# Turning two weight matrices in other stages, and the product with Ws for one tile in eight instead of four

### Which function is being tuned?

```python
# third layer, for each of 8 heads h
Wx = x @ Ws[h] + Wb[h]
s = leaky_relu(Wx[dst] @ a_w[h, :64] + Wx[src] @ a_w[h, 64:] + a_b[h], 0.2)
alpha = segment_softmax(s, dst, n)
out_h = segment_sum(alpha[:, None] * Wx[src], dst, n)
# fourth layer
agg = segment_sum(x[src], dst, n) / max(deg, 1)
x = layernorm(x + relu(x @ W_self.T + agg @ W_neigh.T + b))
```

### What was edited?

The turning of W_self moves from "scores" into "sums2", and that of W_neigh from "scores" into "sums3". In both, the weight's load is issued at tile 4, and its four blocks are turned at tiles 20, 23, 26 and 29, each with a copy on ACT and a subtraction on DVE one and two tiles on. In "sums3" DVE and ACT have their tiles written out instead of looped. "heads" makes the product with Ws for tiles 0, 8, 16, ... (10 of 79, before 20), and "scores" for the other 69 (before 59), of which BY_DVE is now 59 (before 53).

```diff
-def segment_sums(nc, c, name, table, sums, weights=None):
+def segment_sums(nc, c, name, table, sums, w, W, weights=None):
...
+        w.use(st, st.ps("p_w"))
+
+        def turning(t, lag):
+
+            return [k for k in range(KC) if t == 20 + 3 * k + lag]
...
-                over_tiles(act, NET, R, (0, spread_same))
+                for t in range(NET):
+                    spread_same(t, t % R)
+                    for k in turning(t, 1):
+                        w.copy(act, k)
...
-                if weights is None:
-                    over_tiles(dve, NET, R, (0, evacuate))
-                    return
                 for t in range(NET):
+                    for k in turning(t, 2):
+                        w.rest(dve, k)
+                    if weights is None:
+                        evacuate(t, t % R)
+                        continue
...
+                    for k in turning(t, 0):
+                        w.turn(pe, k)
...
                 def store(t, s):
+                    if isinstance(t, int) and t == 4:
+                        w.load(sp, W)
...
                 def store_out(t, s):
-                    if s % 4 == 0:
-                        wait(sp, out_made, t + 4)
+                    if s == 0:
+                        wait(sp, out_made, t + 8)
...
                 def rest(t, s):
-                    if s % 4 == 0:
-                        wait(dve, xT.hi_made, t + 4)
+                    if s == 0:
+                        wait(dve, xT.hi_made, t + 8)
...
                 def evacuate(t, s):
-                    if s % 4 == 0:
-                        wait(dve, product, t + 4)
-                        wait(dve, out_stored, 4 * t)
+                    if s == 0:
+                        wait(dve, product, t + 8)
+                        wait(dve, out_stored, 2 * t)
...
                 def multiply(t, s):
-                    if s % 4 == 0:
-                        wait(pe, xT.made, t + 4)
+                    if s == 0:
+                        wait(pe, xT.made, t + 8)
                         wait(pe, out_made, t)
...
-def edge_softmax(nc, c, uv, weights, turned_weights, x2, wx, head_weights):
+def edge_softmax(nc, c, uv, weights, x2, wx, head_weights):
...
-        tiles = [t for t in range(NT) if t % 4]
-        BY_DVE, EARLY = 53, 60
+
+        tiles = [t for t in range(NT) if t % 8]
+        BY_DVE, EARLY = 59, 60
...
-                for w, _ in turned_weights:
-                    w.turn(pe)
                 softmax = softmax_on_pe(pe)
```

More of the change, by code:

```diff
@@ L1122, in _ @@
                         evacuate(t - 1, (t - 1) % R)
-                evacuate(NET - 1, (NET - 1) % R)
+                if weights is not None:
+                    evacuate(NET - 1, (NET - 1) % R)
             @block.tensor
@@ L2103, in _ @@
                         sp.wait_ge(stored[s], 16 * len(range(s, NT, 2)))
-                sp.wait_ge(out_stored, 16 * len(range(0, NT, 4)))
+                sp.wait_ge(out_stored, 16 * len(range(0, NT, 8)))
             @block.gpsimd
@@ L2139, in rest @@
                 def rest(t, s):
-                    if s % 4 == 0:
-                        wait(dve, xT.hi_made, t + 4)
+                    if s == 0:
+                        wait(dve, xT.hi_made, t + 8)
                         wait(dve, product, t)
-                        rest_of_blocks(nc, xT.lo[0][:, :, :], p_turn[0], xT.hi[0][:, :, :]).then_inc(xT.made, 4)
+                        rest_of_blocks(nc, xT.lo[0][:, :, :], p_turn[0], xT.hi[0][:, :, :]).then_inc(xT.made, 8)
                 def scale_y(t, s):
@@ L2164, in evacuate @@
                 def evacuate(t, s):
-                    if s % 4 == 0:
-                        wait(dve, product, t + 4)
-                        wait(dve, out_stored, 4 * t)
-                        nc.vector.tensor_tensor(out[:, :], p_out[:, :], bias[:, :], ALU.add).then_inc(out_made, 4)
+                    if s == 0:
+                        wait(dve, product, t + 8)
+                        wait(dve, out_stored, 2 * t)
+                        nc.vector.tensor_tensor(out[:, :], p_out[:, :], bias[:, :], ALU.add).then_inc(out_made, 8)
                 over_tiles(dve, NT, 8, (6, evacuate_uv), (7, evacuate), (1, add), (1, norm_sums),
@@ L2189, in copy_turned @@
                         .then_inc(xf_made, 1)
-                    if s % 4 == 0:
+                    if s == 0:
                         wait(act, product, t)
-                        copy_blocks(nc, xT.hi[0][:, :, :], p_turn[0]).then_inc(xT.hi_made, 4)
+                        copy_blocks(nc, xT.hi[0][:, :, :], p_turn[0]).then_inc(xT.hi_made, 8)
                 over_tiles(act, NT, 8, (2, lambda t, s: norm.root(act, t, s % 4)), (4, copy_turned), (3, norm_scale))
@@ L2208, in turn @@
                     wait(pe, xf_made, t - 1)
-                    if s % 4 == 2:
-                        wait(pe, xT.made, t + 2)
+                    if s == 2:
+                        wait(pe, xT.made, t + 6)
                     turn_blocks(nc, c, p_turn[s % 2], res[s % 2]).then_inc(turned, 1)
@@ L2221, in multiply @@
                 def multiply(t, s):
-                    if s % 4 == 0:
-                        wait(pe, xT.made, t + 4)
+                    if s == 0:
+                        wait(pe, xT.made, t + 8)
                         wait(pe, out_made, t)
-                        multiply_halves(nc, p_out[:, :], xT, 0, range(KC), w_halves, range(KC)).then_inc(product, 4)
+                        multiply_halves(nc, p_out[:, :], xT, 0, range(KC), w_halves, range(KC)).then_inc(product, 8)
                 over_tiles(pe, NT, 8, (4, turn), (5, multiply_uv), (5, multiply))
@@ L2246, in load, with turn, copy @@
         sp.dma_start(self.w_in[:, :, :], W.rearrange("(k p) n -> p k n", p=P)).then_inc(self.landed, 16)
-    def turn(self, pe):
+    def turn(self, pe, k):
         pe.wait_ge(self.landed, 16)
[L2251 to L2262, removed]
+        wait(pe, self.made, k)
+        for m in range(KC):
+            ins = self.nc.tensor.transpose(self.bank[:, m * P:(m + 1) * P], self.w_in[:, m, k * P:(k + 1) * P],
+                                           self.ident[:, :])
+        ins.then_inc(self.turned, 1)
+    def copy(self, act, k):
+        act.wait_ge(self.turned, k + 1)
+        self.nc.scalar.copy(self.hi[0][:, k, :], self.bank[:, :]).then_inc(self.hi_made, 1)
     def rest(self, dve, k):
@@ L2277, in edge_softmax @@
         gathered = [st.slots(st.dma_sem, f"gathered{part_of}_", 2) for part_of in ("early", "late")]
-        p_w = st.ps("p_w")
-        for w, _ in turned_weights:
-            w.use(st, p_w)
-        tiles = [t for t in range(NT) if t % 4]
-        BY_DVE, EARLY = 53, 60
+        tiles = [t for t in range(NT) if t % 8]
+        BY_DVE, EARLY = 59, 60
         xt, out = st.slots(st.sb, "xt", 4, [P, D]), st.slots(st.sb, "out", 4, [P, D])
@@ L2365, in _ @@
             def _(sp):
-                for w, W in turned_weights:
-                    w.load(sp, W)
                 for n in range(len(tiles) + 3):
@@ L2403, in _ @@
             def _(act):
-                for w, _ in turned_weights:
-                    w.copy(act)
                 softmax = softmax_on_act(act)
@@ L2461, in _ @@
                 V.tensor_tensor(bias_rows[32:TOKENS, :], bias[32:TOKENS, :], bias_rows[32:TOKENS, :], ALU.subtract)
-                for w, _ in turned_weights:
-                    for k in range(KC):
-                        w.rest(dve, k)
                 dve.wait_ge(keys_turned, 1)
@@ L2832, in build @@
             with nc.sbuf_tensor("weights", [P, GROUPS * GT, HEADS], F32) as weights:
-                edge_softmax(nc, c, uv, weights, [(w_self, ins["L3_gnn_W_self"]), (w_neigh, ins["L3_gnn_W_neigh"])],
-                             x2, wx, head_weights)
-                segment_sums(nc, c, "sums2", wx, sums[2], weights)
+                edge_softmax(nc, c, uv, weights, x2, wx, head_weights)
+                segment_sums(nc, c, "sums2", wx, sums[2], w_self, ins["L3_gnn_W_self"], weights)
             combine(nc, c, x2, sums[2], w_self, ins["L3_gnn_b"], x3, from_x3)
-            segment_sums(nc, c, "sums3", x3, sums[3])
+            segment_sums(nc, c, "sums3", x3, sums[3], w_neigh, ins["L3_gnn_W_neigh"])
             last_layer(nc, c, x3, from_x3, sums[3], w_neigh, out)
```

### Where does the old version spend its time?

How to read it: one execution, slowest core, us unless ns; L and a number is a source line. 1 busy time by engine, 2 the same in 40 slices (tenths; PEclk the granted TensorE clock), 3 DMA queues, 4 the chain that set the end, 5 groups by cost and what they waited for, 6 DMA issues and landing times. The chain is left out here.

```text
span 3729.8 us, 60985 instructions
## 1 busy us (share of the span) xinstructions
PE 3313.5 (89%) x15219; PEld 2486.9 (67%) x15219; DVE 2653.2 (71%) x5916; ACT 1389.2 (37%) x3126; POOL 1972.6 (53%) x2280
## 2 busy tenths in 40 slices
PE   7999999969999799999687998688797779976998
PEld 6888888846666577777524887677685247742776
DVE  5445433359999599999823998899346868843998
ACT  1111111139998466666543111455212122221222
POOL 0233310047666499999764775333575667754332
PEclk9999999979999899999898999677798989998999
DMA  4333344345554544444296766677454979988998
GB/s 143 123 112 114 113 118 164 133 148 160 162 162 138 166 150 139 146 143 141 94 303 230 216 218 186 198 254 253 124 169 130 354 256 308 315 287 284 291 297 260
DMA packets 410462, 718.10 MB, mean 193 GB/s; under 512 B 111390, under 2 KB 113997, under 8 KB 410333
## 3 DMA queue, kind: packets, MB, share of 16 engines
q1 hardware_dynamic: 344044, 524.77, 42.8%
q0 software_dynamic: 66288, 191.78, 16.8%
HBM read 421.49 MB, written 294.76 MB: 192 GB/s over the span
## 5 line engine op out<-in xcount | busy, mean ns | idle before, releaser
L549 DVE TENSOR_TENSOR sort_res<-sort_p_out,sort_bias 128x512 f32<-128x512 f32 x158 | 108.9, 689 | 266.9 <-PE sort_p_out L280 173.6
L267 PE MATMUL sort_p_out<-sort_w_hi,sort_xT_hi 128*128 128x512 f32 x632 | 247.1, 391 | 0.0
L267 PE MATMUL sort_p_out<-sort_w_lo,sort_xT_hi 128*128 128x512 f32 x632 | 247.1, 391 | 0.0
L2112 POOL TENSOR_TENSOR heads_xt<-heads_xt,heads_shift_row 128x512 f32<-128x512 f32 x79 | 104.4, 1324 | 187.1 <-DMA heads_xt<-x 162.8
L267 PE MATMUL sort_p_out<-sort_w_hi,sort_xT_lo 128*128 128x512 f32 x632 | 182.9, 412 | 0.0
L1109 DVE COPY sums_res<-sums_p_sum 128x512 f32<-128x512 f32 x158 | 108.2, 690 | 91.1 <-DMA sums<-sums_res 61.6
L730 ACT COPY sort_oht<-sort_p_turned 79x125 f32<-79x125 f32 x80 | 20.9, 261 | 338.1 <-PE sort_p_tile L661 338.1
L782 POOL CAST sort_pos_i<-sort_rank 125x1 int32 (+1 forms) x80 | 17.2, 215 | 244.2 <-DVE sort_rank L538 222.0
L295 ACT CAST conv_aT_hi<-conv_p_agg 128x512 fp32r<-128x512 f32 x79 | 46.4, 587 | 253.8 <-PE conv_p_agg L306 253.8
L267 PEld LDWEIGHTS sort_p_out<-sort_w_lo,sort_xT_hi 128*128 128x128 f32 x632 | 119.2, 189 | 26.2
L267 PEld LDWEIGHTS sort_p_out<-sort_w_hi,sort_xT_hi 128*128 128x128 f32 x632 | 118.9, 188 | 25.7
(11 more groups left out here) (476 smaller groups left out, 11119.3 us busy)
## 6 DMA issues: line engine op xcount, KB each, us to landing
sums<-sums_res SPq DMA_DIRECT2D x237, 256.0 KB, 4.6
sums<-attention_w SPq DMA_DIRECT2D x80, 256.0 KB, 2.0
from_src<-sort_res SPq DMA_DIRECT2D x79, 256.0 KB, 2.0
from_dst<-sort_res SPq DMA_DIRECT2D x79, 256.0 KB, 2.2
from_x<-sort_res SPq DMA_DIRECT2D x79, 256.0 KB, 2.0
update_fx<-from_x SPq DMA_DIRECT2D x79, 256.0 KB, 2.7
x<-update_res SPq DMA_DIRECT2D x79, 256.0 KB, 4.1
conv_xt<-x SPq DMA_DIRECT2D x79, 256.0 KB, 3.0
```

Source lines behind the costliest of these rows:

```text
L267: ins = nc.tensor.matmul(out, x_half[:, i, :], w_half[:, j, :], start=n == 0, stop=n == len(products) - 1)
L549: nc.vector.tensor_tensor(res[n][s % 2][:, :], p_out[n][:, :], bias[n][:, :], ALU.add)\
L2112: nc.gpsimd.tensor_tensor(xt[s][:, :], xt[s][:, :], shift_row[:, :], ALU.add).then_inc(shifted, 1)
```

### How fast was the old version?

| what | value |
|---|---|
| median of three runs | 3729.21 us |
| the profiled execution, its own time | 3731.49 us |
| its span in the trace | 3729.8 us |
| PE busy | 3313.5 us (89%) |
| DVE busy | 2653.2 us (71%) |
| GpSimd busy | 1972.6 us (53%) |
| ACT busy | 1389.2 us (37%) |
| first gather of "scores" on GpSimd | 2630.60 us |
| first gather of "sums2" on GpSimd | 2876.71 us |
| 2400 to 2430 us ("heads") | PE 25.43, DVE 26.78 of 30 us; clock 0.73; DMA 0.77 |
| 2700 to 2730 us ("scores") | PE 30.00, DVE 12.82 of 30 us; clock 1.00; DMA 0.57 |

### What was predicted before the run?

The prediction took "heads" to be set by a loop of DVE, ACT and PE handing tiles on, with the Ws product across it; -26 ("heads") + 4 ("scores") + 6 (sums stages) = -16 us gave 3713 us, range 3698 to 3727.

### Did it help?

The kernel needs nearly the same time, 0.16% more.

The changed kernel takes 3735.09 us, the median of 20 runs (3728.61 to 3742.05), against 3727.71 us of the kernel before in 20 runs. The ratio is 1.0016, with a 95% interval of 1.0009 to 1.0022: slower by about 6 us (the medians lie 7.4 us apart), where 3713 us was forecast. The change is clear of the noise, but smaller than 0.3%.

The account below looks back on a forecast made before the run.

Parts of the forecast that it names:

- the gain that was forecast for "heads": In "heads": 21 us for some nine products taken out in mid-stage plus about 5 us at the end, about 26 us less.
- The weights in the sums stages cost 3 us each: In "sums2" and "sums3": loading a weight of 1.05 MB costs 3 us in each stage, 6 us together.
- The blocks' work fits into the gaps: In "sums2" and "sums3": the work on the weights' blocks goes into the gaps, adding nothing to the 6 us.
- Four tiles without a product take 11.2 us instead of 13.56, so each product taken out is worth 2.4 us: In "heads", mid-stage: tiles away from a product follow in 2.84 us; some nine products out give 21 us.
- The last product, of tile 76, gives about 5 us at the end: At the end of "heads": DVE's wait of 5.40 us behind tile 76's product goes, for about 5 us.
- "scores" is 4 us longer, since the gathers and not TensorE start the softmax: In "scores": GpSimd's last gathers start the softmax; four more late tiles take about 16 us, eating slack; 4 us longer.
- The sum that was written for the other side: Whole kernel: transfers hold "heads", giving only 6 us; "scores" 16 us longer, sums stages 6: 3745 us; chance of slower 0.07.

### Why was the prediction wrong?

The measured outcome has one main cause: each of the two weights is loaded in a stage that sums rows over edges ("sums2", "sums3") as one transfer of 1.05 MB in front of the stores of the sums. DVE then waits 5.25 us in "sums2" and 5.76 us in "sums3" for a result buffer. With both loads moved ahead into "scores", and everything else as changed, the two stages fell from 155.7 and 158.9 us to 148.1 and 153.5 us (147.2 and 152.8 before), and the kernel came to 0.9987 of before (0.9977 to 0.9997) instead of 1.0016 (1.0009 to 1.0022). That is what turns the sign. Each of the five kernels that had the loads at this place shows such a wait, 4.5 to 6.2 us in "sums2" and 5.8 to 7.4 us in "sums3", against 1.8 and 2.6 us before. The second cause is that most of the gain that was forecast for "heads" was never there: the stage gave 14.8 us of the 26.

"heads" works 79 tiles in a loop. For each tile DVE, ACT and TensorE make a small product, uv, and for some tiles TensorE also the large one with Ws. Its time is told below in nine groups of eight tiles, cut where DVE reads uv. Step by step:

- **The weights in the sums stages cost 3 us each.** This term was mis-sized: the stages are 8.5 and 6.1 us longer in the traces of the change (5.5 to 8.5 and 3.8 to 8.5 over the five kernels). It counted bytes at the stage's rate, 366 GB/s, as if a transfer only took its share. The load is one burst, and the stores behind it have four buffers: a store issued among the first tiles took up to 13.4 us to land. With the same bytes in four pieces between the stores the longest took 7.0 us, and "sums2" came down to 147.8 us. There even the 3 us were not seen. In "sums3" the pieces were not seen to help (157.4 us, and a store still took up to 10.3 us to land), and why is open. The Trainium skill says in "DMA: Bandwidth & Descriptors", section "Queues, rings and completion order", that on each DMA engine the descriptors of one issuing engine are consumed in ring order; the trace agrees, with the 13.4 us of a store issued behind the load.
- **The blocks' work fits into the gaps.** That work is the turning of a weight's four blocks on TensorE, with a copy on ACT and a subtraction on DVE for each. Right as far as single traces tell: with the loads gone and the turning left in place, the stages are 0.9 and 0.7 us longer than before.
- **Four tiles without a product take 11.2 us instead of 13.56, so each product taken out is worth 2.4 us.** This step failed. It took one gap of 2.84 us between two tiles for the pace of tiles away from a product. The gap was not away from one: the two tiles started at 2482.74 and 2485.58 us of that trace, TensorE ran the product's 12 matmuls from 2483.15 to 2487.58 us, and the next gap was 4.22 us. With all products out of "heads", tiles take 3.1 us each, at a granted clock of 0.50 where before had 0.74: 24.9 us for eight, against 26.2 with one product in eight and 27.8 with two. A product removed in mid-stage is worth 1.6 us, that is with the lower clock that came with it; nine groups gave 14.1 us, not 21.
- **What holds the pace at 3.1 us** is not one thing that was found. The granted clock of TensorE fell from 0.74 to 0.60, but when three matmuls more in a tile, whose result nobody reads, brought it back to 0.76 the groups took 26.6 us; whether the clock holds the groups and those matmuls eat what it gives back was not parted. Without GpSimd's addition DVE's busy time fell by 32 us in the nine groups, and they took 26.1 us each: the time moved into waits for transfers of y and uv and for TensorE's uv product, the latter all at the tile behind a product with Ws, where the step took 5.1 us against 3.0 us for the others. So with DVE relieved the product does stand across the loop, and with the product gone DVE shows 215.88 of 224 us busy, part of it waiting. No run took out both. Which latency of the loop decides was not measured.
- **The last product, of tile 76, gives about 5 us at the end.** This failed too. The wait of 5.40 us went, and waits of 2.12, 2.33, 2.62 and 1.24 us came in its place. The end of the stage went from 20.0 to 19.4 us. TensorE ran these last tiles at its lower level of 1.2 GHz, four transposes in 1.11 us against 0.66 us at the higher one, but that is not shown to be the cause: with the three matmuls more in a tile, at a clock of 0.85, the end took 19.3 us.
- **"scores" is 4 us longer, since the gathers and not TensorE start the softmax.** Right: it is 4.4 us longer. The softmax's step on the last gathers began 201.9 us after the first gather (203.9 before), though eight blocks of turning had gone, and four more late tiles took 17.7 us, where 16 was forecast. Before, this was close: DVE waited only 0.60 us for the gathers. With the turning taken out and the products divided as before it waited 23.05 us, and "scores" took 246.5 us against 245.4.
- **The sum.** -26 + 4 + 6 was -16 us; the traces have -14.8 + 4.4 + 14.6, with 0.4 us in the other stages: +4.6. More than half of the error of 20.6 us, 11.2, is in "heads", and 8.6 is in the sums stages. The sum that was written for the other side, 3745 us, had too little gain in "heads" and too much loss in "scores"; it did not have the stall of the stores, which took the kernel past zero.

### What carries over to other kernels?

A large load that is issued on the queue of a stage's stores is not priced by its bytes: ask how long the stores behind it will take to land, and whether the result buffers last that long. Put it into a stage whose transfers have slack. Pieces of the stores' own size, placed between the stores, took the loss away in one of the two stages here and not in the other.

One gap between two neighbouring tiles is not the pace of a loop without its heavy step: see what the other engines do meanwhile, and whether the next gap takes the time back. Average over whole periods, and where a stage is a loop of hand-overs near balance, expect less than the removed work and look for the idle time that takes its place.

### What did the hardware show?

In "heads", operations of DVE take longer when GpSimd's addition of 128x512 runs in the same loop. DVE's multiplication and addition on two inputs of 128x512 take 0.78 us on average in the change, with single ones of 1.65 and 1.78 us, and 0.69 us when GpSimd's addition is left out. A step of the norm on 128x1 takes 0.45 and 0.14 us. So DVE's busy share of the nine groups, 90% with the addition and 77% without it at nearly the same time (236.1 and 235.1 us), overstates what DVE has to do. The Trainium skill says in "SBUF — State Buffer", section "SBUF: two separate sides", that the two engines share a pair of ports as an exclusive lock: when a DVE operation with two inputs in SBUF meets a GpSimd operation that reads SBUF, the one that started first has the pair for its whole instruction and the other is blocked. The runs agree, with 0.78 against 0.69 us.

The clock that TensorE was granted in "heads" fell from step to step as matmuls were taken away: 0.74 with two products in eight tiles, 0.60 with one, 0.50 with none. It came back to 0.76 with one product and three matmuls more in each other tile.
